# Moving the layer-0 operands, its steps and the first loads of a two-layer MoE kernel

## The chip, the cores and the metric

The kernel runs on one core of one Trainium2 chip. The metric is the device time of one execution in microseconds (us), the median of several runs. The profile is one further execution, taken by the hardware profiler.

## The reference

The input x is 8 items of 256 tokens by 256 channels, fp32. Two layers with residuals are computed.

```python
# layer 0: base linear plus 8 LoRA experts (rank 16), mixed with cond_8[b, e]
out  = einsum('btc,oc->bto', x, W_base) + b_base
h    = einsum('btc,erc->bter', x, As)
x    = x + out + 2.0 * einsum('bter,eor,be->bto', h, Bs, cond_8)
# layer 1: gemma MLPs, hidden size 1024; 2 of 8 experts per item, and a shared one
w, sel = top_k(softmax(cond_8), 2); w = w / w.sum()
mlp(x, g, u, d) = (gelu_tanh(x @ g) * (x @ u)) @ d
x    = x + sum_e dense_w[b, e] * mlp(x, g_e, u_e, d_e) + mlp(x, g_s, u_s, d_s)
```

## The kernel before, in words

Every fp32 product is made of three fp32r matmuls: each operand is split in a high part (`*_hi`, written by ScalarE as a Copy to fp32r) and a low part (`*_lo`, the difference, written by VectorE), and TensorE adds lo·hi, hi·lo and hi·hi (`product`, L627 to L632). Each matmul has a weight load of 128x128 (the stationary operand) and 256 columns of the moving operand.

The 8 items go through in 4 pairs (`PAIRS`). Pair 0 and pair 3 are written out, pairs 1 and 2 are one hardware loop. A pair has 24 steps (`STEPS`): 8 for the chunks of the shared MLP (both items at once) and 16 for "quarters" of the chosen experts (two chunks of one item). The order of steps is the list `KINDS`, shared, routed, routed and so on; pair 0 has its own `FIRST_KINDS`, which begins with two shared steps. In step s TensorE does 24 matmuls of gate and up (`gate_up`, L719) into two pairs of PSUM banks and then the 12 matmuls of the down product of step s - 2 (`down`, L821, `LAG`); ScalarE makes the gelu (L364), the high parts of the quarter or shared chunk that is used two steps later (L357, L342) and of the hidden values (L384); VectorE multiplies gelu and up (L555, L558) and makes the low parts (L464).

Layer 0 of the next pair rides in the steps of this one. Its weights are made for each item: TensorE multiplies A by the mixed B (`lora`, L634, 12 matmuls), VectorE adds `base` (`w0_make`, L478), both engines split the sum (`w0_part`, L321 and L483), TensorE multiplies them by x (`layer0`, L690, 24 matmuls), VectorE adds bias and x (`x1_make`, L487), and both split x1 (`x1_part`). At which step of the pair each part is issued on all engines stands in L57: x and mixed B at steps 3 and 4 (one item each), `lora` at 6, the w0 work at 8 and 9, `layer0` at 11, the x1 work at 13 and 14.

All loads and stores go through SyncE's queue in an order written out by hand (`load_pair`, L235). The x of the next pair (`load_x`, L215) is issued in pair 0 at quarter 4, which stands behind the load of quarter 3 and of a shared chunk (`load_shared`), and these wait for VectorE to have freed their buffers. The matmul operands' places in SBUF follow from the order of the `sb(...)` calls (L93 to L125): tiles follow one another, each rounded up to 32 bytes. `stationary_offset`, `moving_offset` and `hid_offset` are unused tiles that shift what follows. With them, every stationary operand (`a_*`, `w0_*`, `s_*`, `w_*`) begins at 32 bytes and every moving one (`x_*`, `mixed_b_*`, `x1_*`, `hid_*`) at 224 bytes, modulo 256: the moving operand lies 64 bytes below the stationary one in all products.

The start (L874 to L881) is TensorE's own: 15 bf16 matmuls on zeros (`keep_busy`), `first_lora`, 7 more on zeros, `first_layer0` for both items with three on zeros inside (L678), five fp32r matmuls whose result is not used (`keep_steady`, L870: the weights there are read 8 elements further on, 96 bytes apart from x), then pair 0. Beside it ScalarE runs, in this order, exp for the router (L404), x_hi of item 0 (L405), a one-element gelu that pulls in gelu's table (L406), w0_hi of both items (L408), x_hi of item 1 and more; GpSimd makes both x_lo (L298). In pair 0 the first steps are issued pass by pass (`first_two_steps`, `gate_up_by_passes`) rather than product by product.

Of the kernel before, what the change touches and what calls it, by code (L numbers as in the profile page):

```python
# [6 lines left out]
def cond_resid_kernel(nc, x, small, base_wT, experts, shared, outT, B, E):  # L7
# [15 lines left out]
    F32, F32R, BF16, U32 = mybir.dt.float32, mybir.dt.float32r, mybir.dt.bfloat16, mybir.dt.uint32  # L23
    ALU, ACT, AX = mybir.AluOpType, mybir.ActivationFunctionType, mybir.AxisListType

    P = 128
    H, T = x.shape[0] // B, x.shape[1]
    KH = H // P
    ITEMS = 2
    PT = ITEMS * T  # L30
    IC = KH * T
# [20 lines left out]
    RAW = 4  # L52
    SPLIT = 4
    AHEAD = 2
    TOP = 8
    WARM, WARM_LORA, WARM_X_LO, STEADY = 15, 7, 3, 5
    X_STEP, LORA_STEP, W_STEP, L0_STEP, X1_STEP = 3, 6, 8, 11, 13  # L57

    def kinds_of(it):

# [24 lines left out]
    with ctx:  # L85
        def sb(name, shape, dt=F32):
            return ctx.enter_context(nc.sbuf_tensor(name, shape, dt))
# [3 lines left out]


        x_in = sb("x_in", [P, ITEMS * IC])  # L93
        small_in = sb("small_in", [P, B_AT + H])
        bias, mix = small_in[:, BIAS_AT:LOGITS_AT], sb("mix", [P, B])
        a_raw, b_raw = small_in[:, A_AT:BIAS_AT], small_in[:, B_AT:B_AT + H]
        base = sb("base", [P, KH * H])
        w0 = sb("w0", [P, 2, KH * H])
        x1 = sb("x1", [P, 2 * ITEMS * IC])
        sb("stationary_offset", [P, 16])  # L100
        a_hi, a_lo = sb("a_hi", [P, H], F32R), sb("a_lo", [P, H], F32R)
        w0_hi, w0_lo = sb("w0_hi", [P, 2, KH * H], F32R), sb("w0_lo", [P, 2, KH * H], F32R)
        sb("moving_offset", [P, 48])
        x_hi, x_lo = sb("x_hi", [P, ITEMS * IC], F32R), sb("x_lo", [P, ITEMS * IC], F32R)
        mixed_b_hi, mixed_b_lo = sb("mixed_b_hi", [P, 2 * H], F32R), sb("mixed_b_lo", [P, 2 * H], F32R)
        x1_hi, x1_lo = sb("x1_hi", [P, 2 * ITEMS * IC], F32R), sb("x1_lo", [P, 2 * ITEMS * IC], F32R)
        table = sb("table", [P, 4])

# [61 lines left out]
        y_stored = [sem(f"y_stored{m}") for m in range(KH)]  # L170
        last_y_done, last_y_stored = sem("last_y_done"), sem("last_y_stored")

        x_v = x.rearrange("(b k p) t -> p (b k) t", p=P, k=KH)
        outT_v = outT.rearrange("(k p) t -> p k t", p=P)

        def out_of(it, i, m):
# [28 lines left out]
        def cols(start, n):  # L205
            return slice(start, start + n) if isinstance(start, int) else bass.ds(start, n)
# [5 lines left out]
        def _(sp):  # L212
            numbers = top_e[:].rearrange("p b n -> p (b n)")

            def load_x(it):  # L215
                sp.wait_ge(x1_done, it * ITEMS)
                sp.dma_start(x_in[:].rearrange("p (n t) -> p n t", t=T),
                             x_v[:, cols(it * (ITEMS * KH), ITEMS * KH), :]).then_inc(x_loaded, 16)

            def load_first_x(i):  # L220
                sp.dma_start(x_in[:, i * IC:(i + 1) * IC].rearrange("p (k t) -> p k t", t=T),
                             x_v[:, i * KH:(i + 1) * KH, :]).then_inc(first_x_loaded[i], 16)

            def load_shared(j):
                if j >= 2:
# [9 lines left out]
            def load_pair(it, first=False, last=False):  # L235
                for r in range(ROUTED):
                    if r == RAW + AHEAD and not first:

                        store_y(it - 1)
                    if r == RAW and not last:  # L240
                        load_x(it + 1)
                    item, choice = r // (2 * QUARTERS), r // QUARTERS % 2
                    if r % QUARTERS == 0:
                        if first and r == 0:
                            sp.wait_ge(chosen, 1)
                        elif first and item > 0:
                            sp.wait_ge(chosen, B)
                        e = sp.value_load(numbers[0:1, cols(it * (ITEMS * TOP) + item * TOP + choice, 1)],
                                          min_val=0, max_val=E - 1)
                        row = sp.snap(e * (QUARTERS * P))  # L250
                    if not first or r >= RAW:

                        sp.wait_ge(w_lo_done, it * ROUTED + (r - RAW + 1))
                    elif r == RAW - 1:
                        sp.wait_ge(s_lo_done, 2)
                    if first and r == 0:
                        sp.dma_start(w_raw[:, 0, 0:CW], experts[bass.ds(row, P), 0:CW]) \
                          .then_inc(first_half_w_loaded, 16)
                        sp.dma_start(w_raw[:, 0, CW:QW], experts[bass.ds(row, P), CW:QW]).then_inc(w_loaded[0], 16)
                    else:  # L260
                        sp.dma_start(w_raw[:, r % RAW, :], experts[bass.ds(row + (r % QUARTERS) * P, P), :]) \
                          .then_inc(w_loaded[r % RAW], 16)
                    if first and r % PER_S == PER_S - 1 and 2 + r // PER_S < CHUNKS:
                        load_shared(2 + r // PER_S)
# [1 line left out]
            sp.dma_start(small_in[:, 0:BIAS_AT], small[:, 0:BIAS_AT]).then_inc(a_loaded, 16)  # L266
            sp.dma_start(small_in[:, BIAS_AT:], small[:, BIAS_AT:]).then_inc(small_loaded, 16)
            load_first_x(0)
            sp.dma_start(base[:].rearrange("p (k n) -> p k n", k=KH), base_wT.rearrange("(k p) n -> p k n", p=P)) \
              .then_inc(base_loaded, 16)  # L270
            load_first_x(1)
            load_shared(0)
            load_shared(1)
# [29 lines left out]
        def _(act):  # L303
# [55 lines left out]
            def pair(it, first=False, last=False):  # L359
                for s, (is_shared, n) in enumerate(kinds_of(it)):  # L360
# [24 lines left out]
                    if not last:  # L385
                        for i in range(ITEMS):
                            if s == X_STEP + i:
                                mixed_b_part(it + 1, i)
                                x_part(it + 1, i)
                            if s == W_STEP + i:  # L390
                                w0_part(it + 1, i)
                            if s == X1_STEP + i:
                                x1_part(it + 1, i)
# [8 lines left out]
                mixed_b_part(0, i)  # L402
            act.wait_ge(routing, 2)
            nc.scalar.activation(shifted[:], shifted[:], ACT.Exp).then_inc(shifted_exp, 1)  # L404
            x_part(0, 0)  # L405
            nc.scalar.activation(table[:, 2:3], table[:, 3:4], ACT.Gelu_apprx_tanh)  # L406
            for i in range(ITEMS):
                w0_part(0, i)  # L408
            x_part(0, 1)
# [12 lines left out]
        def _(dve):  # L422
# [122 lines left out]
            def pair(it, first=False, last=False):  # L545
                for s, (is_shared, n) in enumerate(kinds_of(it)):
# [33 lines left out]
                    if not last:  # L580
                        for i in range(ITEMS):
                            if s == X_STEP + i:
                                mixed_b_part(it + 1, i)
                                x_part(it + 1, i)
                            if s == W_STEP + i:
                                w0_make(it + 1, i)
                                w0_part(it + 1, i)
                            if s == X1_STEP + i:
                                x1_make(it + 1, i)
                                x1_part(it + 1, i)  # L590
# [35 lines left out]
        def _(pe):  # L626
# [240 lines left out]
                for _ in range(n):  # L867
                    nc.tensor.matmul(out_ps[0][:, 0:T], idle[:, 0:P], idle[:], start=True, stop=True)

            def keep_steady(n):  # L870
                for _ in range(n):
                    nc.tensor.matmul(out_ps[0][:, 0:T], w0_hi[:, 0, 8:8 + P], x_hi[:, 0:T], start=True, stop=True)

            pe.wait_ge(idle_set, 1)  # L874
            keep_busy(WARM)
            pe.wait_ge(a_hi_done, 1)
            first_lora()
            keep_busy(WARM_LORA)
            first_layer0()
            keep_steady(STEADY)  # L880
            pair(0, first=True)  # L881
            for it in range(1, PAIRS - 1):
                pair(it)
# [48 lines left out]
```

## Time and profile before

| what | us |
|---|---|
| runs, median of 3 | 422.0 |
| lowest, highest run | 421.66, 437.12 |
| the profiled execution's own time | 422.17 |
| its span, first to last instruction | 420.4 |
| TensorE busy in it | 414.9 |
| VectorE, ScalarE busy in it | 281.3, 229.7 |

The span is what the trace shows; 1.77 us lie around it. "PE" is TensorE's matmuls, "PEld" its weight loads, "DVE" VectorE, "ACT" ScalarE, "POOL" GpSimd, "SP" SyncE. One row of the timeline is a start, a duration, the engine, the line, the operation, the tiles (buffer numbers left out, so `l_ps` is l0_ps), how many like it follow one another, and in brackets the idle time before it and what ended it. A matmul's duration includes its way through the array and overlaps the next one's: what a matmul costs is the distance from its start to the next start.

### The profile page before, as it was taken

The page shows a single profiled execution, that of the slowest core. Times are in us where ns is not written, and L with a number is a line of the kernel's source. Part 1 is how long each engine was busy: PE and PEld are TensorE (multiplying, and loading weights), DVE is VectorE, ACT ScalarE, POOL GpSimd, SP SyncE. Part 2 cuts the span into 40 slices and gives each one's busy share as a digit, 9 for nine tenths or more (in the row PEclk, how much of TensorE's full clock was granted, in tenths as well). Part 3 has the DMA queues.
Part 4 walks back from the last instruction along what each step waited for, and adds up shares of the span by engine and source line. Part 5 has one row for each costly group of instructions (what it writes and reads, how often), then busy time and mean ns, then how long its engine had stood idle before and what let it go on. Part 6 is the DMA issues. An engine that isn't in the chain of part 4 may idle for free.

```text
span 420.4 us, 9056 instructions
## 1 busy us (share of the span) xinstructions
PE 414.9 (99%) x3630; PEld 412.8 (98%) x3630; DVE 281.3 (67%) x365; ACT 229.7 (55%) x305; POOL 3.6 (1%) x8
## 2 busy tenths in 40 slices
PE   7999999999999999999999999999999999999997
PEld 6999999999999999999999999999999999999997
DVE  5889685877587576576567847577556666655653
ACT  7746654756557445464545745356545545554441
POOL 3000000000000000000000000000000000000000
PEclk9999999999999999999999999999999999999999
DMA  7744334446544244224544323424424643242001
GB/s 248 268 163 177 140 137 189 175 164 220 201 152 169 114 151 149 72 81 151 201 151 164 117 93 130 151 76 141 147 96 143 202 151 113 113 145 82 2 0 51
DMA packets 14662, 58.79 MB, mean 140 GB/s; under 512 B 1440, under 2 KB 4512, under 8 KB 14624
## 3 DMA queue, kind: packets, MB, share of 16 engines
q1 hardware_dynamic: 14624, 58.24, 39.7%
q8 instruction: 29, 0.48, 0.5%
q14 instruction: 9, 0.07, 0.1%
HBM read 56.14 MB, written 2.10 MB: 139 GB/s over the span
## 4 chain that ended last, share of the span: by engine, by line
PE 97%; DMA 1%; SPq 0%; DVE 0%; issue 0%; ACT 0%
PE gate_ps L630 10%; PE up_ps L632 10%; PE gate_ps L632 10%; PE up_ps L630 10%; PE up_ps L631 10%; PE gate_ps L631 10%; PE out_ps L632 9%; PE out_ps L630 9%; PE out_ps L631 9%; PE l_ps L630 2%; PE l_ps L632 2%; PE l_ps L631 2%; DMA base<-base_wT 1%; PE up_ps L814 1%; PE gate_ps L814 1%; PE l_ps L684 1%
## 5 line engine op out<-in xcount | busy, mean ns | idle before, releaser
L464 DVE TENSOR_TENSOR w_lo<-w_raw,w_hi 128x1536 fp32r<-128x1536 f32 (+1 forms) x65 | 112.4, 1729 | 9.1 <-ACT w_hi L357 9.1
L364 ACT ACTIVATE gelu<-gate_ps 128x512 f32<-128x512 f32 x96 | 57.0, 594 | 88.6 <-PE gate_ps L632 87.0
L357 ACT ACTIVATE w_hi<-w_raw 128x1536 fp32r<-128x1536 f32 x63 | 93.5, 1484 | 3.8 <-PE out_ps L632 3.8
L384 ACT ACTIVATE hid_hi<-hid 128x512 fp32r<-128x512 f32 x96 | 60.5, 631 | 61.4 <-DVE hid L555 37.6
L558 DVE SCALAR_TENSOR_TENSOR hid<-gelu,route_w,up_ps 128x512 f32<-128x512 f32 x64 | 47.7, 745 | 64.6 <-PE up_ps L632 41.8
L464 DVE TENSOR_TENSOR hid_lo<-hid,hid_hi 128x512 fp32r<-128x512 f32 x96 | 66.0, 687 | 18.7 <-ACT hid_hi L384 18.7
L630 PE MATMUL gate_ps<-x_hi,w_lo 128*128 128x256 f32 x248 | 68.6, 277 | 0.4 <-issue 0.4
L631 PE MATMUL up_ps<-x_lo,w_hi 128*128 128x256 f32 x248 | 68.6, 276 | 0.0
L631 PE MATMUL gate_ps<-x_lo,w_hi 128*128 128x256 f32 x248 | 68.6, 276 | 0.0
L632 PE MATMUL gate_ps<-x_hi,w_hi 128*128 128x256 f32 x248 | 68.5, 276 | 0.0
L632 PE MATMUL up_ps<-x_hi,w_hi 128*128 128x256 f32 x248 | 68.5, 276 | 0.0
L630 PE MATMUL up_ps<-x_hi,w_lo 128*128 128x256 f32 x248 | 68.5, 276 | 0.0
L630 PE MATMUL out_ps<-hid_hi,w_lo 128*128 128x256 f32 x224 | 62.0, 277 | 0.0
L631 PE MATMUL out_ps<-hid_lo,w_hi 128*128 128x256 f32 x224 | 61.9, 276 | 0.0
L632 PE MATMUL out_ps<-hid_hi,w_hi 128*128 128x256 f32 x224 | 61.9, 276 | 0.0
L630 PEld LDWEIGHTS gate_ps<-x_hi,w_lo 128*128 128x128 f32 x248 | 46.6, 188 | 0.6 <-issue 0.6
L630 PEld LDWEIGHTS up_ps<-x_hi,w_lo 128*128 128x128 f32 x248 | 46.6, 188 | 0.0
L632 PEld LDWEIGHTS gate_ps<-x_hi,w_hi 128*128 128x128 f32 x248 | 46.6, 188 | 0.0
L631 PEld LDWEIGHTS up_ps<-x_lo,w_hi 128*128 128x128 f32 x248 | 46.6, 188 | 0.0
L632 PEld LDWEIGHTS up_ps<-x_hi,w_hi 128*128 128x128 f32 x248 | 46.6, 188 | 0.0
L631 PEld LDWEIGHTS gate_ps<-x_lo,w_hi 128*128 128x128 f32 x248 | 46.6, 188 | 0.0
L630 PEld LDWEIGHTS out_ps<-hid_hi,w_lo 128*128 128x128 f32 x224 | 42.1, 188 | 0.0
(145 smaller groups left out, 851.0 us busy)
## 6 DMA issues: line engine op xcount, KB each, us to landing
w_raw<-experts SPq DMA_DIRECT2D x63, 768.0 KB, 4.4
s_raw<-shared SPq DMA_DIRECT2D x7, 384.0 KB, 3.0
outT<-y SPq DMA_DIRECT2D x7, 256.0 KB, 2.8
x_in<-x SPq DMA_DIRECT2D x3, 512.0 KB, 5.0
w_raw<-experts SPq DMA_DIRECT2D x2, 384.0 KB, 3.4
x_in<-x SPq DMA_DIRECT2D x2, 256.0 KB, 4.1
w_raw<-shared SPq DMA_DIRECT2D x1, 384.0 KB, 5.6
base<-base_wT SPq DMA_DIRECT2D x1, 256.0 KB, 4.6
```

What stands on the lines that cost most here:

```text
L357: nc.scalar.activation(w_hi[:, r % SPLIT, :], w_raw[:, r % RAW, :], ACT.Copy).then_inc(w_hi_done, 1)
L364: nc.scalar.activation(gelu[:, s % 2, :], gate_ps[s % 2][:], ACT.Gelu_apprx_tanh) \
L384: nc.scalar.activation(hid_hi[:, s % HB, :], hid[:, s % 2, :], ACT.Copy).then_inc(hid_hi_done, 1)
L464: return nc.vector.tensor_tensor(out, value, hi.bitcast(F32), ALU.subtract)
L558: ins = nc.vector.scalar_tensor_tensor(hid[:, s % 2, :], gelu[:, s % 2, :], w, up_ps[s % 2][:], ALU.mult, ALU.mult)
L630: nc.tensor.matmul(out, wl, xh, start=start, stop=False, skip_group_check=items_share_bank)
L631: nc.tensor.matmul(out, wh, xl, start=False, stop=False, skip_group_check=items_share_bank)
L632: return nc.tensor.matmul(out, wh, xh, start=False, stop=stop, skip_group_check=items_share_bank)
L684: ins = nc.tensor.matmul(l0_ps[i][:, m * T:(m + 1) * T], w0_part[:, i, w], x_part[:, c], start=n == 0 and m == 0 and k == 0, stop=n == len ...
L814: ins = nc.tensor.matmul(ps[s % 2][:, out], weights[:, w], x(k)[x_part], start=number == 0 and g == 0 and k == 0, stop=number == len(passe ...
```

## The change

Four things are done. (1) `x_hi` and `x_lo` are allocated right behind `x_in`, and the A, mixed-B and w0 operands further forward with other padding. By the sizes, `a_*`, `mixed_b_*`, `x1_*`, `s_*`, `w_*` and `hid_*` stay at their places modulo 256 bytes; `w0_*` begins at 224 and `x_*` at 128, so the moving operand of layer 0 lies 96 bytes below its stationary one, all others 64. The five `keep_steady` matmuls go. (2) `lora` moves from step 6 to 5, the w0 work of both items to step 5 (it was at 8 and 9), `layer0` from 11 to 7, the x1 work from 13 and 14 to 9 and 10. (3) The one-element gelu is issued right behind the exp, ahead of x_hi of item 0. (4) x and `base` lie in HBM so that a partition's data of one item is one row of 2 KB (before: two rows of 1 KB), and in pair 0 the load of the next x is issued one quarter earlier, ahead of quarter 3.

```diff
-    WARM, WARM_LORA, WARM_X_LO, STEADY = 15, 7, 3, 5
-    X_STEP, LORA_STEP, W_STEP, L0_STEP, X1_STEP = 3, 6, 8, 11, 13
+    WARM, WARM_LORA, WARM_X_LO = 15, 7, 3
+    X_STEP, LORA_STEP, W_STEP, L0_STEP, X1_STEP = 3, 5, 5, 7, 9
...
         x_in = sb("x_in", [P, ITEMS * IC])
+        x_hi, x_lo = sb("x_hi", [P, ITEMS * IC], F32R), sb("x_lo", [P, ITEMS * IC], F32R)
         small_in = sb("small_in", [P, B_AT + H])
...
+        sb("a_offset", [P, 16])
+        a_hi, a_lo = sb("a_hi", [P, H], F32R), sb("a_lo", [P, H], F32R)
+        sb("mixed_b_offset", [P, 48])
+        mixed_b_hi, mixed_b_lo = sb("mixed_b_hi", [P, 2 * H], F32R), sb("mixed_b_lo", [P, 2 * H], F32R)
         base = sb("base", [P, KH * H])
         w0 = sb("w0", [P, 2, KH * H])
+        w0_hi, w0_lo = sb("w0_hi", [P, 2, KH * H], F32R), sb("w0_lo", [P, 2, KH * H], F32R)
         x1 = sb("x1", [P, 2 * ITEMS * IC])
-        sb("stationary_offset", [P, 16])
-        a_hi, a_lo = sb("a_hi", [P, H], F32R), sb("a_lo", [P, H], F32R)
-        w0_hi, w0_lo = sb("w0_hi", [P, 2, KH * H], F32R), sb("w0_lo", [P, 2, KH * H], F32R)
-        sb("moving_offset", [P, 48])
-        x_hi, x_lo = sb("x_hi", [P, ITEMS * IC], F32R), sb("x_lo", [P, ITEMS * IC], F32R)
-        mixed_b_hi, mixed_b_lo = sb("mixed_b_hi", [P, 2 * H], F32R), sb("mixed_b_lo", [P, 2 * H], F32R)
         x1_hi, x1_lo = sb("x1_hi", [P, 2 * ITEMS * IC], F32R), sb("x1_lo", [P, 2 * ITEMS * IC], F32R)
...
-                             x_v[:, i * KH:(i + 1) * KH, :]).then_inc(first_x_loaded[i], 16)
+                sp.dma_start(x_in[:, i * IC:(i + 1) * IC], x_v[:, i, :]).then_inc(first_x_loaded[i], 16)
...
-                    if r == RAW and not last:
+                    if r == (RAW - 1 if first else RAW) and not last:
                         load_x(it + 1)
...
-            sp.dma_start(base[:].rearrange("p (k n) -> p k n", k=KH), base_wT.rearrange("(k p) n -> p k n", p=P)) \
-              .then_inc(base_loaded, 16)
+            sp.dma_start(base[:], base_wT).then_inc(base_loaded, 16)
...
-                            if s == W_STEP + i:
+                            if s == W_STEP:
                                 w0_part(it + 1, i)
...
             nc.scalar.activation(shifted[:], shifted[:], ACT.Exp).then_inc(shifted_exp, 1)
+            nc.scalar.activation(table[:, 2:3], table[:, 3:4], ACT.Gelu_apprx_tanh)
             x_part(0, 0)
-            nc.scalar.activation(table[:, 2:3], table[:, 3:4], ACT.Gelu_apprx_tanh)
...
-                            if s == W_STEP + i:
+                            if s == W_STEP:
                                 w0_make(it + 1, i)
                                 w0_part(it + 1, i)
...
             first_layer0()
-            keep_steady(STEADY)
             pair(0, first=True)
```

## Rows read from the trace of the kernel before

**Rows 1.** The page: busy time by engine, and the granted TensorE clock in 40 slices.
```profile
PE 414.9 (99%) x3630; PEld 412.8 (98%) x3630; DVE 281.3 (67%) x365; ACT 229.7 (55%) x305; POOL 3.6 (1%) x8
...
PEclk9999999999999999999999999999999999999999
```

**Rows 2.** The page: the chain that ended last, by engine.
```profile
PE 97%; DMA 1%; SPq 0%; DVE 0%; issue 0%; ACT 0%
```

**Rows 3.** Timeline of PE in pair 0: step 5 and the start of step 6.
```profile
30.26 0.28 PE L630 MATMUL gate_ps<-x_hi,w_lo 128*128 128x256 f32 x1
...
34.38 0.28 PE L632 MATMUL out_ps<-hid_hi,w_hi 128*128 128x256 f32 x1
35.07 0.36 PE L630 MATMUL gate_ps<-x_hi,w_lo 128*128 128x256 f32 x1 [0.41 <-issue]
```

**Rows 4.** Timeline of PE later in pair 0: one step's first matmul and the next step's.
```profile
100.45 0.28 PE L630 MATMUL gate_ps<-x_hi,w_lo 128*128 128x256 f32 x1
...
104.53 0.28 PE L630 MATMUL gate_ps<-x_hi,w_lo 128*128 128x256 f32 x1
```

**Rows 5.** Windows: pair 1, and the first steps of pair 0 (busy us, counts, clock, DMA).
```profile
112.70:214.80 102.10, 102.10 (x904) 102.10 (x902) 68.90 (x83) 56.66 (x74) 0.00 (x0) 1.00 0.41 140
...
16.70:41.10 24.40, 23.99 (x206) 23.81 (x205) 21.34 (x44) 15.79 (x23) 0.00 (x0) 1.00 0.49 182
```

**Rows 6.** The chain that ended last, its pieces in the start (start, us, what).
```profile
2.11 4.55 DMA base<-base_wT
...
7.41 0.64 ACT w_hi L325
```

**Rows 7.** Timeline of all engines in the start.
```profile
5.82 1.28 ACT L406 ACT_TABLE_LOAD   x1
...
6.68 1.29 DVE L481 TENSOR_TENSOR w<-l_ps,base 128x512 f32<-128x512 f32 x2 [0.43 <-DMA base<-base_wT]
7.12 0.20 ACT L406 ACTIVATE table<-table 128x1 f32<-128x1 f32 x1
...
9.24 1.30 POOL L298 TENSOR_TENSOR x_lo<-x_in,x_hi 128x512 fp32r<-128x512 f32 x1 [2.02 <-ACT x_hi L318]
...
11.13 0.69 DVE L464 TENSOR_TENSOR x_lo<-x,x_hi 128x512 fp32r<-128x512 f32 x1
...
11.30 0.75 PE L872 MATMUL out_ps<-x_hi,w_hi 128*128 128x256 f32 x5
```

**Rows 8.** The same timeline: PE inside `first_layer0`, and in the first steps of pair 0.
```profile
9.12 0.62 PE L684 MATMUL l_ps<-x_hi,w_lo 128*128 128x256 f32 x4
...
10.03 0.62 PE L684 MATMUL l_ps<-x_hi,w_lo 128*128 128x256 f32 x4
...
11.88 0.40 PE L747 MATMUL gate_ps<-x_hi,s_hi 128*128 128x256 f32 x2
...
13.77 0.40 PE L747 MATMUL gate_ps<-x_hi,s_hi 128*128 128x256 f32 x2
```

**Rows 9.** Timelines of ACT, DVE and SP in pair 0, to step 4.
```profile
30.68 0.63 ACT L318 ACTIVATE x_hi<-x_in 128x512 fp32r<-128x512 f32 x1 [2.32 <-DMA x_in<-x]
...
33.21 1.76 DVE L464 TENSOR_TENSOR w_lo<-w_raw,w_hi 128x1536 fp32r<-128x1536 f32 x1 [0.57 <-ACT w_hi L357]
...
14.04 1.45 SPq L261 DMA_DIRECT2D w_raw<-experts  x2
...
26.20 0.43 SPq L217 DMA_DIRECT2D x_in<-x  x1
```

**Rows 10.** Timeline of DVE in step 8 of pair 0: the w0 work of one item.
```profile
49.80 0.69 DVE L481 TENSOR_TENSOR w<-l_ps,base 128x512 f32<-128x512 f32 x1
...
51.79 0.74 DVE L558 SCALAR_TENSOR_TENSOR hid<-gelu,route_w,up_ps 128x512 f32<-128x512 f32 x1
```

**Rows 11.** DMA issues by tile: count, KB each, median us to landing.
```profile
x_in<-x SPq DMA_DIRECT2D x3, 512.0 KB, 5.0
...
s_raw<-shared SPq DMA_DIRECT2D x7, 384.0 KB, 3.0
```

More of the change, by code:

```diff
@@ L26, in cond_resid_kernel @@
     P = 128
-    H, T = x.shape[0] // B, x.shape[1]
+    H = outT.shape[0]
+    T = outT.shape[1] // B
     KH = H // P
@@ L171, in cond_resid_kernel @@
         last_y_done, last_y_stored = sem("last_y_done"), sem("last_y_stored")
-        x_v = x.rearrange("(b k p) t -> p (b k) t", p=P, k=KH)
+        x_v = x.rearrange("(b p) n -> p b n", p=P)
         outT_v = outT.rearrange("(k p) t -> p k t", p=P)
@@ L216, in load_x @@
                 sp.wait_ge(x1_done, it * ITEMS)
-                sp.dma_start(x_in[:].rearrange("p (n t) -> p n t", t=T),
-                             x_v[:, cols(it * (ITEMS * KH), ITEMS * KH), :]).then_inc(x_loaded, 16)
+                sp.dma_start(x_in[:].rearrange("p (i n) -> p i n", n=IC),
+                             x_v[:, cols(it * ITEMS, ITEMS), :]).then_inc(x_loaded, 16)
             def load_first_x(i):
-                sp.dma_start(x_in[:, i * IC:(i + 1) * IC].rearrange("p (k t) -> p k t", t=T),
-                             x_v[:, i * KH:(i + 1) * KH, :]).then_inc(first_x_loaded[i], 16)
+                sp.dma_start(x_in[:, i * IC:(i + 1) * IC], x_v[:, i, :]).then_inc(first_x_loaded[i], 16)
             def load_shared(j):
@@ L868, in keep_busy @@
                     nc.tensor.matmul(out_ps[0][:, 0:T], idle[:, 0:P], idle[:], start=True, stop=True)
-            def keep_steady(n):
-                for _ in range(n):
-                    nc.tensor.matmul(out_ps[0][:, 0:T], w0_hi[:, 0, 8:8 + P], x_hi[:, 0:T], start=True, stop=True)
             pe.wait_ge(idle_set, 1)
@@ L911 @@
     arrays = {
-        "x": a["x"].transpose(0, 2, 1).reshape(B * H, T),
+        "x": a["x"].transpose(0, 2, 1).reshape(B, K, P, T).transpose(0, 2, 1, 3).reshape(B * P, K * T),
         "small": np.concatenate([
@@ L919 @@
         ], axis=1),
-        "base_wT": a["L0_cond_W_base"].T,
+        "base_wT": a["L0_cond_W_base"].T.reshape(K, P, H).transpose(1, 0, 2).reshape(P, K * H),
         "experts": w,
```

## The prediction

> **What bounds the kernel now.** I read the page first. TensorE is busy for 99% of the span, at a granted clock that never leaves full speed [rows 1], and 97% of the chain that ended last is TensorE [rows 2]. So the time is 3630 matmuls times the distance between two starts, plus the start-up before that stream runs, plus its stalls. Next I read the timeline for that distance, and it is not one number. In step 5 of pair 0, 35 distances lie between 30.26 and 34.38: 4.12 / 35 = 117.7 ns. Then comes the only stall in the stream, 0.69 us from start to start [rows 3]. Later, one step of 36 matmuls takes 104.53 - 100.45 = 4.08 us: 113.3 ns [rows 4], and the window of the whole of pair 1 shows the same (900 matmuls in 102.1 us; the 904 counted there include those cut by the window's edges), at clock 1.00 in both stretches [rows 5]. I call these the long and the short spacing. Both hold for hundreds of matmuls of all kinds, by passes or by products, so the spacing is a state that keeps itself, and it is set anew when the stream restarts: layer 0 of the start runs short (8 in 10.03 - 9.12 = 0.91 us, 114 ns), after the next gap it is long (16 in 13.77 - 11.88 = 1.89 us, 118 ns) [rows 8], and after the stall at 34.4 it is short [rows 3, 4]. Two restarts of three ended short. Some 3372 matmuls (3600 without the 30 extra ones minus 36 of the start and 192 of steps 0 to 5) lie behind the stall, and 3372 x 4.4 ns = 14.8 us: just what the highest of the three runs has over the median, 437.12 - 422.0 = 15.1. I read that run as one that stayed long after the stall. This is the number that matters here; all else is about one microsecond.
>
> **The change part by part**, against the profiled execution's 422.17 us.
>
> *keep_steady goes.* Five matmuls, 11.88 - 11.30 = 0.58 us of TensorE's own time [rows 7, 8]. Behind them stand x1_hi's four matmuls (0.47 us) and then the wait for x1_lo, which VectorE ends at 11.13 + 0.69 = 11.82. Without the five, TensorE is there at 11.30 + 0.47 = 11.77 and waits some 0.1 us. Value -0.5; bounds -0.58 and -0.3 (the wait in the worst case also costs a slow restart of 0.2).
>
> *2 KB rows and the table.* The start hangs on base: issued at 2.11, landed 4.55 us later, then w0 on VectorE, w0_hi on ScalarE at 7.41 [rows 6]. VectorE had idled only 0.43 us before it [rows 7], so that is the most that a faster base can give. The rows of before show no DMA of x or base in 2 KB rows; x in 1 KB rows took 5.0 us for 512 KB, a shared chunk in 3 KB rows 3.0 us for 384 KB [rows 11], per KB 9.8 against 7.8 ns. 256 KB of base and 256 KB of x ahead of it at a row size nearer to 1 KB than to 3 KB: I take 0.2, bounds 0 and 0.43. The table move alone gives nothing: ScalarE was free at 7.32 (7.12 + 0.20) and took w0_hi at 7.41 when w0 was there. But it clears the way for an earlier base. Its price is that x_hi of item 0 comes 1.28 + 0.20 = 1.5 us later, at about 6.8; GpSimd's x_lo of 1.3 us [rows 7] ends then at 8.1, and TensorE wants it four matmuls after 7.9, at 8.4. Hidden with 0.3 to spare; if base comes the full 0.43 earlier, the cover is gone and it costs 0.05. Item 1's chain (x_hi behind w0_hi, x_lo on GpSimd) moves with w0_hi. Value -0.2.
>
> *The next x ahead of quarter 3.* This is the stall. x was issued at 26.20 and ScalarE stood 2.32 us for it until 30.68, ahead of quarter 3's high part; so VectorE began its low part at 33.21 and ended at 34.97, and TensorE's step 6 waited for that until 35.07 [rows 9, 3]. Quarters 2 and 3 are issued together from 14.04 to 15.49 [rows 9]; issued between them, x leaves at about 14.5 and lands near 20, eight us ahead of its use at 28.4 (30.68 - 2.32); quarter 3 goes out behind it, about 1.5 us later than before, and has as much spare. Low part of quarter 3 then about 1.7 us earlier, 33.2, before TensorE's step 6 even without what moved in. The stall of 0.57 and the slow restart of 0.08 go: -0.65, bounds 0 and -0.65. What is late next: the mixed B of item 1, wanted by lora, which now stands in step 5 at about 35; by the same chain ready at 34.4, so nothing. SyncE's queue has nothing else behind these loads that is near its need.
>
> *The steps.* No instruction is added. Of lora, w0 and x1 each is issued earlier on TensorE, ScalarE and VectorE; the DMAs are not moved by it. One item's w0 work holds VectorE 51.79 - 49.80 = 1.99 us, 0.70 of it waiting for ScalarE [rows 10]; both now stand in step 5: 4.0 us on top of about 3.1 of the step's own, against a step of 4.1 to 4.2 plus 1.4 of lora. Behind them wait the hid of step 6, and on ScalarE its gelu. The lag is up to 3 us in the loop; up of step 8 needs hid of step 6 some 6 us after it could first be made, w0_lo is wanted by layer 0 about 3.5 us after it is ready, and step 6 is light there (shared). In pair 0 VectorE is 21.34 / 24.40 busy in the first steps [rows 5], so there the spare is smallest, about 1 us at steps 11 to 13. Value 0, bounds 0 and +2.7 (0.9 in each of three pairs). A gain there is excluded: TensorE had no stall in those steps.
>
> *The layout.* Layer 0's 96 matmuls read at 96 bytes' distance instead of 64. Its own spacing isn't shown in a settled state; the nearest rows are keep_steady's five, at the same 96 bytes: 0.58 / 5 = 117 ns, between the two. Against 113.3 that is 96 x 3.5 ns = 0.3 us; bounds 0 and 0.4. What counts is that the stream now changes its distance three times within its run (steps 7 of pairs 0, 1, 2) and once in the start. Before, no such passage was in the running stream. keep_steady in the start was one, and went over to long; but it came three matmuls after a gap. I take it that a passage sets the spacing anew like a restart does, and mostly to short. If so, pair 0 is long up to layer 0 in step 7: 264 + 12 + 24 = 300 matmuls instead of 192, +0.5 us; if the first layer 0 already leaves it short, 192 fewer long ones, -0.85. I take the middle, -0.2, with 0.3 for layer 0's own spacing: +0.1.
>
> The Trainium skill ("TensorE: Matmul & The Clock Gate", Part 2) says that TensorE has two independent SBUF read ports, so that loading the next weights takes nothing from the running matmul. By that the layout is worth nothing and the sum below without the layout's term stands. The trace does not agree as it stands: at one clock the same instructions run at 117.7 and 113.3 ns.
>
> **Sum.** 422.17 - 0.5 - 0.2 - 0.65 + 0 + 0.1 = 420.9; the median of the runs shown lies 0.17 under the profiled one: 420.7. The likeliest case's own range: 419.3 (all bounds low) to 423.4.
>
> **Rivals.**
> *Long for good.* The stall that took the stream from long to short is gone, and nothing else need do it. If the spacing is long in pair 0 and the passages at layer 0 leave it so (or bring it there), the time is 422.0 - 1.35 + 15.1 = 435.8, slower than before. For it: the stream was long for 22 us before the stall and left it only there; keep_steady's 96 bytes ended in long; one run in three had it. Against it: two restarts of three ended short. It decides from the first layer 0 in step 7 of pair 0, at about 45 us.
> *Mixed.* Each passage chooses anew. A pair of 900 matmuls in the long spacing costs 4.0 us, the stretch from the last passage to the end (1476) 6.5: 424.7 to 430.
> *Crowded steps.* VectorE's w0 and x1 work in steps 5, 9 and 10 delays TensorE, three times 0.5 to 0.9: 422 to 423.5. Against it the spare above.
> *No effect of the place.* The distance does nothing (the rule above). Then the state is that of the start-up's last restart, long in this trace, and now with no stall to end it: the same 435.8, or 419.8 where it is short.
> *A still shorter spacing.* If the other distance led to one 3 ns under the short, 3600 matmuls would give 410. Nothing in the rows speaks for it: none is under 113 ns.
>
> **How the numbers follow.** Forecast 0.55, long for good 0.19 (with the no-effect case), mixed 0.15, crowded 0.07, shorter spacing 0.04. Two per cent, about what a measurement of this kernel can tell from no change, is 413.6 to 430.4: faster 0.04, slower 0.20 (long for good, and a little of mixed), within 0.76. The range leaves out the shorter spacing and the long case: 419.0 to 430.5. The likeliest one's own range stands above.
>
> **What would show it.** Right: no gap over 0.3 us in TensorE's rows after the first 13 us; ScalarE without a wait for x near 28; the first gate matmul of step 0 near 11.1 rather than 11.88; the windows of pairs 1 to 3 at 113.3 ns. The first step's length says whether pair 0 is short, the steps on either side of step 7 whether layer 0 is what changes it. Wrong: windows at 117.7 ns behind layer 0 (then the place or the missing stall cost 4 us a pair), a rate under 113, or waits of TensorE for w0_lo, hid or mixed B in steps 5 to 13.

## The result, and the profile after

The kernel after takes 420.51 us, the median of 20 runs from 420.44 to 422.04. The median of the kernel before, now over 20 runs, is 430.75, from 421.66 to 439.39: the change takes 10.2 us off the median. The ratio given with these numbers, 0.9959 with a 95% interval of 0.9940 to 0.9977, compares the undisturbed runs alone, which leaves out the ten runs before that lie far above the lowest, and none of those after.

Sorted, the 20 runs before lie in two groups: nine from 421.66 to 422.33 and one at 424.96, then nothing up to the ten from 436.55 to 439.39. Over all sittings of this study 57 of 121 runs of the kernel before took 436.28 or more, and none lies between 426.42 and 436.28. The granted clock does not tell the groups apart: over all runs here it is 0.992 to 1.000 below 430 us and above. After, 15 runs lie at 420.44 to 420.86 and five at 421.62 to 422.04. The profiled execution after is one of the five: its own time is 421.62 and its span 419.7.

The page after, busy times and clock, to be held against [rows 1]; then its chain by engine, against [rows 2]:

```profile
PE 415.6 (99%) x3625; PEld 413.7 (99%) x3625; DVE 281.7 (67%) x365; ACT 230.1 (55%) x305; POOL 4.0 (1%) x8
...
PEclk9999999999999999999999999999999999999999
```

```profile
PE 98%; DVE 1%; DMA 1%; ACT 0%; issue 0%; SPq 0%
```

Five matmuls fewer, the same engine at the same full clock, and nothing else to be seen: neither kernel's page tells that one of them has 15 us to lose. The timeline of PE after does, from step 7's gate through layer 0 to the gate of step 8:

```profile
39.44 0.28 PE L629 MATMUL gate_ps<-x_hi,s_lo 128*128 128x256 f32 x1
...
43.68 0.28 PE L629 MATMUL l_ps<-x_hi,w_lo 128*128 128x256 f32 x1
...
46.50 0.28 PE L629 MATMUL gate_ps<-x_hi,w_lo 128*128 128x256 f32 x1
```

Step 7 has 36 matmuls between 39.44 and 43.68: 117.8 ns, the long spacing, as [rows 3] had it. Layer 0's 24 take 2.82 us, 117.5 ns. Behind it the stream is short to the end. Windows of the kernel after (stretch, its length, busy time and count of PE, of PEld, of DVE, ACT and POOL, clock, DMA):

```profile
50.00:140.00 90.00, 90.00 (x797) 90.00 (x796) 66.25 (x78) 53.68 (x69) 0.00 (x0) 1.00 0.52 177
160.00:240.00 80.00, 80.00 (x708) 80.00 (x708) 55.05 (x64) 45.09 (x58) 0.00 (x0) 1.00 0.41 142
260.00:415.00 155.00, 155.00 (x1370) 155.00 (x1369) 95.79 (x109) 80.46 (x102) 0.00 (x0) 1.00 0.31 106
```

A matmul of 0.28 us that reaches over either edge is counted, some 2.4 per window; 90 us / 794.6 and 155 us / 1367.6 are both 113.3 ns, the rate of pair 1 in [rows 5].

Step 4 of pair 0 after, on ACT and DVE, for [rows 9]:

```profile
27.56 0.62 ACT L317 ACTIVATE x_hi<-x_in 128x512 fp32r<-128x512 f32 x1
```

```profile
30.65 1.75 DVE L463 TENSOR_TENSOR w_lo<-w_raw,w_hi 128x1536 fp32r<-128x1536 f32 x1
```

No wait for x stands in brackets any more, and quarter 3's low part begins at 30.65 instead of 33.21. SyncE issues x at 14.07:

```profile
14.07 0.43 SPq L218 DMA_DIRECT2D x_in<-x  x1
```

The start, on DVE, ACT and PE, for [rows 6, 7 and 8]:

```profile
6.10 0.16 DVE L450 FIND_INDEX8 top_e<-top,prob 128x8 uint32<-128x8 f32 x1
6.18 1.27 DVE L480 TENSOR_TENSOR w<-l_ps,base 128x512 f32<-128x512 f32 x2
```

```profile
6.88 1.23 ACT L324 ACTIVATE w_hi<-w 128x512 fp32r<-128x512 f32 x2 [0.25 <-DVE w L480]
```

```profile
11.01 0.40 PE L746 MATMUL gate_ps<-x_hi,s_hi 128*128 128x256 f32 x2
11.25 0.39 PE L746 MATMUL up_ps<-x_hi,s_hi 128*128 128x256 f32 x2
11.54 0.50 PE L746 MATMUL gate_ps<-x_lo,s_hi 128*128 128x256 f32 x2
```

w0_hi comes at 6.88 instead of 7.41, and step 0 begins at 11.01 instead of 11.88. Between 11.25 and 11.54 lies the wait for x1_lo that keep_steady had covered: 0.29 us for two matmuls, and 0.34 for the next two up to 11.88, where 0.24 is usual.

### The profile page after: what moved, and what is told of

It reads as the page before. It is cut to its first block, busy times and chain, and to the rows that moved or that the text cites. A ratio compares the mean times of both kernels' runs of the same rounds, so it can differ in the third digit from the quotient of the medians.

```text
span 419.7 us, 9046 instructions
## 1 busy us (share of the span) xinstructions
PE 415.6 (99%) x3625; PEld 413.7 (99%) x3625; DVE 281.7 (67%) x365; ACT 230.1 (55%) x305; POOL 4.0 (1%) x8
## 4 chain that ended last, share of the span: by engine, by line
PE 98%; DVE 1%; DMA 1%; ACT 0%; issue 0%; SPq 0%
PE up_ps L629 10%; PE gate_ps L629 10%; PE gate_ps L631 10%; PE up_ps L631 10%; PE up_ps L630 10%; PE gate_ps L630 10%; PE out_ps L631 9%; PE out_ps L629 9%; PE out_ps L630 9%; PE l_ps L629 2%; PE l_ps L631 2%; PE l_ps L630 2%; PE up_ps L813 1%; PE gate_ps L813 1%; PE l_ps L683 1%; PE gate_ps L746 1%
## 5 line engine op out<-in xcount | busy, mean ns | idle before, releaser
L630 PEld LDWEIGHTS out_ps<-hid_lo,w_hi 128*128 128x128 f32 x224 | 42.1, 188 | 0.0
```

What stands on the lines that cost most here:

```text
L630: nc.tensor.matmul(out, wh, xl, start=False, stop=False, skip_group_check=items_share_bank)
```

## The experiments

The numbers of each are its timed runs. "Place" is the start of an operand modulo 256 bytes, stationary / moving.

### Whether layer 0's place ends the long spacing

**e1.** The kernel after, layer 0 at 224 / 160, so 64 bytes apart as all others.

```diff
+        sb("x_offset", [P, 8])
         x_hi, x_lo = sb("x_hi", [P, ITEMS * IC], F32R), sb("x_lo", [P, ITEMS * IC], F32R)
...
-        sb("a_offset", [P, 16])
+        sb("a_offset", [P, 8])
```

> The kernel after, with the moving operand of layer 0 at 64 bytes below its stationary one, as in all other products; nothing else differs. Theory (the passage through layer 0 at 96 bytes ends the long spacing): nothing ends it now, so an execution keeps the spacing that its start-up left. The profiled start-up left 117.8 ns; runs at about 435 to 436 us in a good part of the executions, all of them if the start-up always ends long, and no window behind step 7 changes its rate. Rival (the steps, the loads or the missing stall keep the stream short): all runs at 420 to 422.

Measured: 434.84 (434.43 to 435.66, 6 runs), 1.0294 of before's lower group (1.0276 to 1.0312). The time is the theory's, but the way there is not. Timeline of PE in e1, the last `out_ps` matmul before layer 0, layer 0's first two, and the first gate matmul behind it; then windows of e1:

```profile
42.44 0.28 PE L632 MATMUL out_ps<-hid_hi,w_hi 128*128 128x256 f32 x1
42.55 0.28 PE L630 MATMUL l_ps<-x_hi,w_lo 128*128 128x256 f32 x1
42.67 0.28 PE L631 MATMUL l_ps<-x_lo,w_hi 128*128 128x256 f32 x1
...
45.38 0.28 PE L630 MATMUL gate_ps<-x_hi,w_lo 128*128 128x256 f32 x1
```

```profile
18.50:38.00 19.50, 19.50 (x174) 19.50 (x173) 18.19 (x43) 11.70 (x18) 0.00 (x0) 1.00 0.51 180
...
66.00:140.00 74.00, 74.00 (x631) 74.00 (x630) 51.66 (x58) 43.21 (x55) 0.00 (x0) 1.00 0.54 186
```

19.5 us / 171.6 is 113.6 ns, 74 us / 628.6 is 117.7. The stream was short in pair 0, layer 0's own 24 matmuls in step 7 took 2.83 us (118 ns), and behind them it stayed *long*, though its two operands are 64 bytes apart like everyone's. So a passage does set the spacing; but it is not the distance within layer 0 that says to which side. Both its operands lie 64 bytes lower than the neighbours', and its first and last matmul run beside a neighbour's weights.

**e2.** The kernel before with only layer 0 moved, to 32 / 192 (keep_steady at these places too).

```diff
-        sb("moving_offset", [P, 48])
+        sb("moving_offset", [P, 40])
         x_hi, x_lo = ...
+        sb("mixed_b_offset", [P, 8])
         mixed_b_hi, mixed_b_lo = ...
...
-                    nc.tensor.matmul(out_ps[0][:, 0:T], w0_hi[:, 0, 8:8 + P], x_hi[:, 0:T], start=True, stop=True)
+                    nc.tensor.matmul(out_ps[0][:, 0:T], w0_hi[:, 0, 0:P], x_hi[:, 0:T], start=True, stop=True)
```

> The kernel before, with only layer 0's distance set to 96 bytes (keep_steady's matmuls stay, at 96 too); steps, loads and table as before. Theory: the stream may still be long after the stall at 34 us, but not behind layer 0 of step 11, at 63 us; so no run above 425, and the median near 422 to 423. Rival: half of the runs at 436 to 437 as before, since the place does nothing.

Measured: 423.27 (422.80 to 427.09, 12 runs), none near 436, while before, on the same chip beside it, had 14 long runs of 27. One of the 12 lies above the expected limit of 425. Timeline of PE in e2, the first matmul of layer 0 and of step 12's gate; and a window behind it:

```profile
61.66 0.28 PE L631 MATMUL l_ps<-x_hi,w_lo 128*128 128x256 f32 x1
...
64.48 0.28 PE L631 MATMUL gate_ps<-x_hi,w_lo 128*128 128x256 f32 x1
```

```profile
50.00:60.00 10.00, 10.00 (x87) 10.00 (x86) 7.61 (x9) 6.86 (x10) 0.00 (x0) 1.00 0.56 198
66.00:140.00 74.00, 74.00 (x656) 74.00 (x655) 55.23 (x64) 45.88 (x59) 0.00 (x0) 1.00 0.51 176
```

Long before layer 0 (10 us / 84.6 = 118 ns), short behind it (113.2 ns), in an execution whose stall at 34 us had *not* turned it. This one edit alone takes the long runs away, and with them the 10 us of the median.

**e3.** The kernel after, steps back.

```diff
-    X_STEP, LORA_STEP, W_STEP, L0_STEP, X1_STEP = 3, 5, 5, 7, 9
+    X_STEP, LORA_STEP, W_STEP, L0_STEP, X1_STEP = 3, 6, 8, 11, 13
...
-                            if s == W_STEP:
+                            if s == W_STEP + i:
```

> The kernel after, with lora at step 6, w0 at 8 and 9, layer 0 at 11, x1 at 13 and 14. Theory: the switch from 117.8 to 113.3 ns moves to the end of layer 0 in step 11, 4 steps later: 144 matmuls x 4.4 ns = 0.6 us more in executions whose start is long, 0 in those whose start is short; 420.5 to 422.3, no run near 436. Rival (the earlier steps matter for themselves): over 1.5 us slower.

Measured: 420.65 (420.47 to 422.63, 9 runs); six runs at 420.47 to 420.94, three at 422.21 to 422.63, where after has its five at 421.6 to 422.0. As the theory has it: the lower runs don't change, the upper ones are 0.6 us higher. The earlier steps are worth 0.6 us in executions that start long, else nothing; that the upper runs are these is read from their times, as the profiled execution of e3 is a lower one that started short.

**e4.** The kernel after, x issued behind quarter 3 again.

```diff
-                    if r == (RAW - 1 if first else RAW) and not last:
+                    if r == RAW and not last:
```

> The kernel after, with the next x issued in pair 0 behind quarter 3, as before. Theory: ScalarE waits for x again near 28, quarter 3's low part is late, and TensorE stalls 0.5 to 1.5 us in step 5 or 6 (lora now stands there too and wants the mixed B of item 1); the stall gives the spacing a new draw at 34 us, so up to 0.5 us comes back where it ends short. Net +0.1 to +1.2 us: 420.6 to 421.7 in the lower runs. Rival (the load is hidden anyway): unchanged, 420.5.

Measured: 422.58 (421.73 to 423.49, 12 runs), 2.1 us above the kernel after: more than expected. Timelines of ACT and PE in e4:

```profile
30.07 0.63 ACT L317 ACTIVATE x_hi<-x_in 128x512 fp32r<-128x512 f32 x1 [2.16 <-DMA x_in<-x]
```

```profile
34.63 0.28 PE L631 MATMUL l_ps<-mixed_b_hi,a_hi 128*128 128x256 f32 x1
35.50 0.36 PE L629 MATMUL l_ps<-mixed_b_hi,a_lo 128*128 128x256 f32 x1 [0.59 <-DVE mixed_b_lo L473]
```

x is late again, and as expected it is now lora in step 5 that waits, for the mixed B of item 1: 0.87 - 0.12 = 0.75 us, and 0.07 for the slow restart. The profiled execution was long up to the stall besides, 192 x 4.4 ns = 0.8. The rest of the 2.1 us in the median I have not traced.

### Whether the start alone would do

**e5 and e9** (one kernel, two sittings). The kernel after with before's places for all operands: 32 / 224 everywhere, no passage.

```diff
-        x_hi, x_lo = sb("x_hi", [P, ITEMS * IC], F32R), sb("x_lo", [P, ITEMS * IC], F32R)
...
-        sb("a_offset", [P, 16])
-        a_hi, a_lo = sb("a_hi", [P, H], F32R), sb("a_lo", [P, H], F32R)
-        sb("mixed_b_offset", [P, 48])
...
+        sb("stationary_offset", [P, 16])
+        a_hi, a_lo = sb("a_hi", [P, H], F32R), sb("a_lo", [P, H], F32R)
...
+        sb("moving_offset", [P, 48])
+        x_hi, x_lo = sb("x_hi", [P, ITEMS * IC], F32R), sb("x_lo", [P, ITEMS * IC], F32R)
```

> The kernel after with all operands at the places of the kernel before (stationary at 32, moving at 224 modulo 256, layer 0 too), without keep_steady; steps, loads and table as after. Theory (layer 0's other place is a passage that always ends short; without it the stream keeps what the start-up left): two groups of runs, near 420.0 where it starts short (the three layer 0 at 113.3 save 0.3 us) and near 435 where it starts long; by the kernel after, whose lower group of 420.5 holds 14 of 20, about two runs of three in the low group. Rival (the new steps and loads alone make the stream short): all runs at 420 to 421.

> The same kernel as with the common places, once more, for more executions. If its start ends short in two of three draws, as in the kernel after, some of these runs lie near 435; if none does in some 16 runs in all, its start-up ends short as a rule, and the place of layer 0 is not needed beside the new start.

Measured: e5 420.19 (420.05 to 420.61, 6 runs); e9 420.28 with seven runs at 420.10 to 420.72 and one at 435.85. The rival is nearly right: with the new start one run of 14 is long, not one of three. But the one is there, and 435.85 is the time of a stream that stays long to the end. When short, this kernel is 0.3 us faster than the kernel after. So the fall of the median has two causes, and each is nearly enough alone: the new place of layer 0 (e2), and the new start, steps and loads (here). In the kernel after, the place is what catches the executions whose start ends long: the profiled one, and by their times about five of 20. Window of e5, and for the long spacing over the same stretch that of e8 below:

```profile
66.00:140.00 74.00, 74.00 (x655) 74.00 (x655) 53.65 (x61) 43.95 (x57) 0.00 (x0) 1.00 0.57 195
```

**e10.** The same with keep_steady put back.

```diff
             first_layer0()
+            for _ in range(5):
+                nc.tensor.matmul(out_ps[0][:, 0:T], w0_hi[:, 0, 8:8 + P], x_hi[:, 0:T], start=True, stop=True)
             pair(0, first=True)
```

> The kernel with the common places and keep_steady's five matmuls put back at the end of the start. Theory (keep_steady covers the wait for x1_lo, so the restart there falls away, and the stream goes into the steps long): long to the end in most runs, near 436. Rival (keep_steady does nothing to the spacing): 420.7, its own 0.5 us above.

Measured: seven runs at 420.37 to 421.27, six at 436.23 to 436.72. Long in 6 of 13 instead of 1 of 14: keep_steady, which hides the restart at the wait for x1_lo, makes the start end long more often. "Most" was too much. The five are also a passage at another place, and e10 does not tell which of the two does it.

**e7.** The kernel before without keep_steady.

```diff
-            keep_steady(STEADY)
```

> The kernel before without its five keep_steady matmuls. The start is then drawn by the restart at the wait for x1_lo, as after; the stall at 34 us draws again. Theory A (the stall's draw makes the long runs of before): still two groups, about 421.5 and 436.5, in like shares. Theory B (keep_steady makes them): no run above 425.

Measured: eight runs at 420.94 to 423.79, four at 436.37 to 439.10. Theory A: two groups remain, with a smaller share above (4 of 12, against 12 of 25 of before in that sitting, too few to tell the shares apart).

**e8.** The kernel before, only x ahead of quarter 3: no stall.

```diff
-                    if r == RAW and not last:
+                    if r == (RAW - 1 if first else RAW) and not last:
```

> The kernel before with only the next x issued ahead of quarter 3: no stall near 34 us. Theory A: the spacing that the start left holds to the end. The profiled start of before was long behind keep_steady; if that is the rule, all runs near 436.5, no lower group; if the start is drawn too, two groups. Theory B' (the stall is what made the long runs): all runs at 421.4.

Measured: 436.40 (435.96 to 436.72, 6 runs), ratio 1.0335 (1.0314 to 1.0356). Windows of e8:

```profile
18.50:38.00 19.50, 19.50 (x168) 19.50 (x168) 18.08 (x41) 13.54 (x21) 0.00 (x0) 1.00 0.51 181
...
66.00:140.00 74.00, 74.00 (x631) 74.00 (x630) 52.93 (x63) 44.52 (x57) 0.00 (x0) 1.00 0.48 167
```

Long in the first window and in the last, 117.8 and 117.7 ns. The repair of the stall, alone in the kernel before, costs it its whole lower group. By their times all six started long, and the stall of 0.6 us was what gave about half of the executions of before the short spacing.

### What a passage does by itself

e8's stream was long in all six executions, so it is the place to try. All six kernels here are e8 with n unused matmuls behind steps 0 and 1.

```diff
                         first_two_steps()
+                        for _ in range(n):
+                            nc.tensor.matmul(out_ps[0][:, 0:T], W, X, start=True, stop=True)
```

| label | n | W, X | places | runs |
|---|---|---|---|---|
| e11 | 4 | w0_hi[:, 0, 0:P], x_hi[:, 56:56 + T] | 32 / 192 | 6 long (436.47 to 438.52) |
| e13 | 1 | the same | 32 / 192 | 5 long (436.21 to 436.98), 1 short (420.53) |
| e14 | 24 | the same | 32 / 192 | 8 long (438.87 to 439.44), 4 short (423.03 to 423.19) |
| e16 | 3 | w0_hi[:, 0, 8:8 + P], x_hi[:, 0:T] | 64 / 224 | 12 short (420.59 to 421.36) |
| e12 | 4 | the same | 64 / 224 | 6 short (420.82 to 421.51) |
| e15 | 5 | the same | 64 / 224 | 5 long (436.79 to 437.58), 1 short (420.93) |

> The kernel before with the next x ahead of quarter 3, which ran long in all of its 6 executions, and four unused matmuls behind steps 0 and 1 whose x is read 32 bytes lower (weights at 32, x at 192 modulo 256). Theory (a passage in the running stream sets the spacing, whatever it was): short in all executions from 17 us on: 436.4 - 14.8 - 0.8 + 0.5 = 421.3. Rival (it was the new loads and steps around layer 0, not the passage): all at 436.9.

> The same, but the four read their weights 32 bytes higher and x at its usual place (64 and 224), as keep_steady does: the same 96 bytes between the two. Theory 1 (only the distance counts): as the one with x moved, 421.3. Theory 2 (it counts which of the two streams is displaced, since the first and the last of the four run beside a neighbour at the usual place): another result, 436.9 in all.

> The first of the three with one unused matmul instead of four. If a passage is a push at its two edges, one is enough: 420.9 in all. If the stream must settle at the other place first, long: 436.5.

> As the kernel with four unused matmuls whose x is moved, with 24 of them instead of four, as many as one layer 0 has. Four left the stream long; layer 0 at the very same places turned it short at 64 us in the kernel before with layer 0 at 96. Theory L (the number of matmuls at the other place decides on which side the stream comes out): short, 436.4 - 14.8 - 0.8 + 2.8 = 423.6 in all. Rival (what layer 0 does besides, its weights that change with each matmul, decides): 439.2 in all.

> As the kernel with four unused matmuls whose weights are moved, which came out short, with five. Theory L, with the period of three that the spacings at 96 bytes show (117, 120, 115 ns): five leave it at another point of the period, so it may come out long, 437.0; keep_steady's five did. Rival (the displaced weights alone decide): short, 421.4.

> The same with three. Theory L: one of three, four and five at least comes out otherwise than the others. Rival: short, 421.1, and with it all three.

e12 shows that a passage alone can be enough. Timeline of PE around its four, and a window behind:

```profile
17.24 0.40 PE L747 MATMUL gate_ps<-x_hi,s_lo 128*128 128x256 f32 x2
17.48 0.40 PE L747 MATMUL up_ps<-x_hi,s_lo 128*128 128x256 f32 x2
17.71 0.63 PE L853 MATMUL out_ps<-x_hi,w_hi 128*128 128x256 f32 x4
18.18 0.39 PE L814 MATMUL gate_ps<-x_hi,w_hi 128*128 128x256 f32 x2
18.41 0.39 PE L814 MATMUL up_ps<-x_hi,w_hi 128*128 128x256 f32 x2
```

```profile
66.00:140.00 74.00, 74.00 (x655) 74.00 (x654) 55.77 (x65) 44.59 (x58) 0.00 (x0) 1.00 0.52 173
```

Two matmuls take 0.24 and 0.23 us before the four and 0.23 after, and the rate behind is the short one, 15 us below e8 for 0.5 us of extra work. Nothing waits, nothing stalls. e16's profiled execution shows the same: two matmuls in 0.24 us up to 17.30, in 0.23 from 17.65. In the profiled executions of e11, e13 and e15 the stream is long before the extra matmuls and behind them. So the theory that the distance decides does not stand, as all six have 96 bytes, and neither does the one that the kind of displacement decides: with the same one, three and four come out short, five long. The number counts too (theory L), but not by the period of three that e15 was built on: at 96 bytes the distances repeat about by five (118, 117, 120, 117, 115 ns in the trace of the kernel with all at 96, below).

e14 has to be read with its trace. PE around its 24:

```profile
16.65 0.39 PE L747 MATMUL up_ps<-x_hi,s_lo 128*128 128x256 f32 x2
16.88 2.98 PE L853 MATMUL out_ps<-x_hi,w_hi 128*128 128x256 f32 x24
...
20.63 0.39 PE L814 MATMUL gate_ps<-x_lo,w_hi 128*128 128x256 f32 x2
20.86 0.39 PE L814 MATMUL up_ps<-x_lo,w_hi 128*128 128x256 f32 x2
```

Here the stream was short *before* the 24 (two matmuls in 0.23 us), ran at 117 ns in them (2.81 us) and was short again behind. So the start of e8 does not always end long, and the four short runs of e14 need not be the work of the 24: it is likelier that 24 with x moved leave the stream as they find it. Its eight long runs are then at the rival's 439.2, and its short ones 15 to 16 us below. The single short runs of e13 and e15 may be short starts as well; only their long executions were profiled. If so, this start ended long in 30 of 36 executions, and the 18 short runs of e12 and e16 are no luck of the start. What makes e2's layer 0, at the same places as e14's 24, turn the stream is open; its weights change from matmul to matmul, and it stands elsewhere in the stream. A bare shift in time is not what turned e12: e11 has as many extra matmuls, at the same point and of the same length (0.48 us against 0.47), and stayed long in all six runs.

**e6.** e5 with e11's four.

> The same as the common places, and four matmuls that are not used right behind steps 0 and 1, with the weights at 32 and x read at 192 modulo 256 (96 bytes apart). Theory: in the running stream these four are the same passage as a layer 0 at its own place; behind them the stream is short in every execution: 420.0 + 0.5 = 420.5, no run near 435, windows at 113.3 ns from 17 us on. Rival (four are too few, or the passage is not what does it): two groups, 420.5 and 435.5.

Measured: 420.70 (420.55 to 421.24, 10 runs). No long run, but e5's start is short so often that ten runs don't show that the four did it; the profiled execution is short before them and behind, and by e11 they turn nothing short. It is not better than the kernel after (420.51).

### The spacing of a place by itself

All products at one place, by the offsets in the allocations of e5. First all at 96 bytes:

```diff
-        sb("moving_offset", [P, 48])
+        sb("moving_offset", [P, 40])
...
+        sb("s_offset", [P, 8])
...
-        sb("hid_offset", [P, 48])
+        sb("hid_offset", [P, 40])
```

The kernel at 128 bytes has 32, 16 and 32 in place of 40, 8 and 40.

> The kernel after with one place for all products, the moving operand 96 bytes below the stationary one (32 and 192 modulo 256). Theory: at 96 the spacing wanders between 115 and 120 as in layer 0 of the kernel after, mean 117.3 to 117.8, with no short state: all runs near 435. Rival (96 is a good distance in itself): near 420 in all.

> The kernel after with one place for all products, the moving operand 128 bytes from the stationary one (32 and 160). If the two reads disturb each other by their distance in a period of 256 bytes, 128 is as far as can be: one state only, 113.3 ns or below, all runs at 420 or less. If the short state is a matter of 64 bytes alone: 117 to 120 ns, 433 to 440.

Measured: 434.28 (434.22 to 434.36, 4 runs) at 96 bytes, 439.03 (438.99 to 439.11, 4 runs) at 128. Windows, first of the one and then of the other:

```profile
66.00:140.00 74.00, 74.00 (x633) 74.00 (x632) 51.99 (x59) 44.18 (x56) 0.00 (x0) 1.00 0.54 185
```

```profile
66.00:140.00 74.00, 74.00 (x626) 74.00 (x626) 51.04 (x58) 43.93 (x56) 0.00 (x0) 1.00 0.51 178
```

117.3 and 118.7 ns, with runs within 0.14 us of one another: at 96 and at 128 bytes I saw one spacing only, and it is a bad one. At 64 bytes there are two, 113.3 and 117.8. So the place that is good has the two states, and the places with one state have no good one.

## Why the prediction was wrong, and where it was right

**The step that failed is the size of the starting point.** The prediction found both spacings, priced them (14.8 us behind the stall, against 15.1 between runs) and read the highest of three runs as one that stayed long. But its sum starts from 422.17 and 422.0, an execution and a median of three that ended short, and has no term for the executions of before that stay long. That term was put at nothing without a reason, though the prediction's own count was two restarts short of three and one run long of three. So it forecast a change of -1.3 us, 0.3%. In truth the two groups are of about equal weight (57 of 121), the median is 430.75, and the change took 10.2 us off it. The long runs were priced as a danger of the kernel after (0.19) and not as a loss of the kernel before that a passage would end. The time itself was close, 420.7 against 420.51; what it stood against was not.

**"I take it that a passage sets the spacing anew like a restart does, and mostly to short"** was right in effect and wrong in kind. A restart draws: the kernel before, one program, lands on either side. The passage at layer 0 comes out on the same side in every execution of one kernel: short in all 53 runs of the four kernels with layer 0 96 bytes apart (after, e2, e3, e4), long in all six of e1. Other passages left the stream as it was (e11, e13, e14, e6, by their profiled executions). The choice depends on the places and the number, in a way that these runs don't reduce to a rule. That the new place of layer 0 is one that ends short was luck: no row of before could tell it, the one passage in those rows (keep_steady) had ended long, and so does e1's.

**The rival "long for good"** had the right mechanism; its condition, that the passages at layer 0 leave the stream long, did not hold. e8, the repaired stall alone, took 436.4, and the one long run of e9, with the new start and loads and no passage, 435.85, against 435.8 worked out. **"No effect of the place"** gave 435.8 or 419.8. It is refuted by e1 and e2, but e5 and e9 show that 13 of 14 executions were short without the place.

**The terms.** *keep_steady*, -0.5: the five cost 0.58, the wait for x1_lo and its restart (11.25 to 11.88: 0.63 us for what takes 0.47) give back 0.16. *Rows and table*, -0.2: w0_hi is 0.53 us earlier, more than the bound of 0.43. That bound was counted from the end of VectorE's row before the add; with base there in time the add began at 6.18, while that row (6.10 to 6.26) still ran. x_hi of item 0 came 0.84 us later (6.01 against 5.17), not 1.5. Only 0.29 of the 0.53 reach step 0 (11.30 against 11.01): the 20 matmuls of `first_layer0` up to the three on zeros take 2.62 us instead of 2.39, and why is open. Here only sizes were off. *The stall*, -0.65: gone. By e4 it would have been 0.82 with lora in step 5. *The steps*, 0: no wait of PE stands in steps 5 to 13, and e3 shows the same. *Layer 0's own spacing*, +0.3: 72 matmuls at 117.5 instead of 113.3 ns, 0.3 us, and e5 lies 0.3 under the kernel after. *Pair 0 long up to layer 0*: so in the profiled execution, 300 matmuls x 4.4 ns = 1.3 us. That the 15 lower runs after are those that start short fits the 1.2 us between the two groups, but no profile of the kernel after fell among them; e3's did, with 418.6 us of span. Case by case the sum gives 421.6 where the start is long, which is the profiled 421.62, and 420.3 where it is short, against 420.44 to 420.86. The middle that it took, 420.9, is no execution's time, and its low bounds add up to 419.5, not 419.3.

**Whether the two reads are free of each other.** The Trainium skill ("TensorE: Matmul & The Clock Gate", Part 2) says that the two reads have ports of their own and that loading the next weights takes no read bandwidth from the running matmul. The measurement differs from what the prediction worked out from it, that the layout is worth nothing: by place alone the same matmuls take 113.3, 117.3 or 118.7 ns at clock 1.00, and with all at the better place 113.3 or 117.8. No run shows where on their way the time is lost.

## What to carry to other kernels

Where a stream of matmuls bounds a kernel, measure the distance between starts in several windows, and look at all run times, not at their median: two groups of runs and two rates in one trace are one finding. Three runs can't tell the share of either group. A stall may be the only thing that resets such a stream, so repairing it can cost some twenty times what it cost (e8: 14 us for 0.65); repair it together with something that sets the state. And try where the operands lie: here 32 bytes are worth 14 us, and three unused matmuls (e16) turned a kernel of 436.4 us into one of 420.95.

## What the runs showed of the hardware that was not expected

- The distance between the starts of fp32r matmuls of 256 columns depends on where the stationary and the moving operand lie relative to each other: 113.3 or 117.8 ns at 64 bytes modulo 256, 117.3 at 96, 118.7 at 128, at full clock.
- At 64 bytes the stream keeps whichever of the two it has, over thousands of matmuls and over changes of operand, PSUM bank and order.
- A short run of matmuls at another place can switch it without a pause. Behind three or four with the weights 32 bytes higher a stream that was mostly long is short (18 of 18 runs, e12 and e16), behind five it is long (5 of 6, e15). Four or 24 with x 32 bytes lower left it as it was in the profiled executions, long in e11, short in e6 and e14.
- The cause is open. Other distances (0, 32), other numbers, and extra matmuls at the common place were not tried.
